# Row maxima of the third layer's windowed attention: 64 queries by 128 keys a matmul in place of 32 by 96

## The chip, the cores and the metric

One Trainium2 chip, one of its cores. The metric is the device time of one execution in microseconds (us), the median of the runs. The engines are named as the profile names them: PE does matmuls, PEld is its weight loads, DVE is VectorE, ACT is ScalarE, POOL is GpSimd, SP issues DMAs.

## What is computed

A stack of four transformer layers runs over x of 8 sequences by 512 tokens by 128 features. Every layer is a layer norm with an attention and a layer norm with a feed-forward part. The change lies in the attention of the third layer (L2 in the code), which has 16 heads of 8 features and a window:

```
idx = jnp.arange(S)
half = WINDOW_SIZE // 2                      # 32
mask = jnp.abs(idx[:, None] - idx[None, :]) <= half
scores = jnp.einsum('bhqd,bhkd->bhqk', Q, K) / SCALE
scores = jnp.where(mask[None, None], scores, -jnp.inf)
attn = jax.nn.softmax(scores, axis=-1)
```

A query sees itself, 32 keys before it and 32 after. The softmax needs the maximum of each row of masked scores.

## The kernel before

The four layers run as stages parted by barriers. The stage that matters here (`ORDER2`, some 560 to 1300 us of the span) holds the attention of layers L2 and L3 for all 8 sequences, interleaved. Every sequence b is cut into named pieces (`l2_q`, `l2_m0`, `l3_e4`, ...). The table `STEPS2` gives each piece a planned time on each engine, the plan of sequence b is moved by 74.5 b, and sorting by these times gives a fixed order of the pieces for each engine. At run time every engine goes through its list in order and waits on semaphores. So a late piece holds up all that stands behind it on its engine.

PSUM is used in units of two banks (128 partitions by 1024 floats). Three units are handed out in turn in this stage (`UNIT`); PE waits for `drained[u]` before it writes a unit again, and the reader waits for `filled[u]`, which the last matmul of the unit raises.

For the maxima of L2, piece `l2_m{t}` (t = 0 to 3, 128 queries each) fills two units (`half`, 8 heads each). Queries and keys are held as stacks of bf16 parts, so that a head pair's score has 64 rows to contract, in two copies k on partitions 0 to 63 and 64 to 127. The 128 queries of a unit are cut into four blocks of 32 (r), each of which goes to its own 32 columns of the array; each block sees the 96 keys that its window can touch. Per unit PE does

- 8 matmuls that write the mask (L854): a 64 by 32 unit matrix as weights, and the mask of 32 by 96 repeated for 4 heads as the moving side, 384 columns;
- 32 matmuls of scores (L862), added on top: weights 64 by 32 of Q2, 96 columns of K2.

DVE then reduces the unit (L1549), 128 rows of 8 heads by 96 keys, to 8 negated maxima. That makes 8 x 4 x 2 = 64 units in all. When the last pair of a sequence is reduced, POOL splits the maxima in three bf16 parts (`l2_n1`, L1943 to L1949), PE transposes them (`l2_n2`, L618), DVE copies them (L1566), and SP writes them by six DMAs into Q2, where the exponentials' matmuls (`l2_e`) pick them up.

The exponentials use the transposed form, 128 keys by 64 queries: 4 mask matmuls (L876) with a mask `mE` of 64 by 128, 16 score matmuls (L885), and an exponential on ACT (L1813).

The pieces around `l2_m` in the lists that the prediction speaks of: `l2f_o` of the same layer's feed-forward part (L923 on PE, L1084 on DVE, which adds into X), the layer norm statistics and norms (L1056, L1059, L1069 on DVE, L1901 and L1904 on POOL), the transposes `l2a_n` and `l3a_n` (L557), the projections `l2_q` and `l3_q` (L836, L837), the copy of transposed activations on ACT (L1645), L3's exponentials (L965, L980 on PE, L1821 on ACT) and maxima (L953, L1558), and the gathers and scatters of the experts' tokens on POOL (L2001, L1958), indirect DMAs of 128 rows each.

In PE's list, `l2_m0` stands between the feed-forward's up and down projections, `l2_m1` and `l2_m2` behind `l2f_o` with a piece of L3's exponentials between them, and `l2_m3` some 14 us later. The transposes `l3a_n` and `l2a_n` come right behind `l2_m2`, and then `l3_q`. With three units in turn, `l2a_n` takes the unit of `l2_m2`'s first half and `l3_q` that of its second.

Of the kernel before, what the change touches and what calls it, by code (L numbers as in the profile page):

```python
# [7 lines left out]
BF16 = mybir.dt.bfloat16  # L8
# [64 lines left out]
def bc(ap, axis, shape):  # L73
    return ap.unsqueeze(axis).broadcast_to(shape)
# [255 lines left out]
def build(nc, inp, out):  # L330
    with ExitStack() as ctx:
        def sb(name, shape, dt=F32):
            return ctx.enter_context(nc.sbuf_tensor(name, shape, dt))

        PE, V, A, G, S = nc.tensor, nc.vector, nc.scalar, nc.gpsimd, nc.sync
# [14 lines left out]
        Q2 = sb("Q2", [128, 8, T], BF16)  # L350
        K2 = sb("K2", [128, 8, 576], BF16)
# [19 lines left out]
        hb2 = sb("hb2", [128, 3, T])  # L371
        mx = [sb(f"mx{i}", [128, 2, 8, 4]) for i in range(2)]
        rden = sb("rden", [128, 4 * H])
        cb = sb("cb", [128, 864], BF16)
        rt = sb("rt", [128, 1024])
        xr = [sb(f"xr{i}", [128, 4, 132]) for i in range(3)]
        hota = sb("hota", [128, NT, 8])
# [116 lines left out]
        tcs = [tco[:, 2 * l, :, :] for l in range(2)]  # L494
        ots = [tco[:, 2 * l + 1, :, :] for l in range(2)]
        eye64 = cb[:, 128:192]
        mM = cb[:, 192:480].rearrange("p (v k) -> p v k", v=3)
        mE = cb[:, 480:864].rearrange("p (v k) -> p v k", v=3)
        QORD, KORD = [0, 0, 0, 1, 1, 2], [0, 1, 2, 0, 1, 0]
        STACK = [224, 224]  # L500

# [39 lines left out]
        def pe_program(e):  # L541
            e = Seat(e)
# [79 lines left out]
            for name, b in ORDER0["PE"]:  # L622
# [3 lines left out]
                elif name == "l0_q":  # L626
                    u, n, p = unit((name, b))
# [4 lines left out]
                elif name == "l0_kv":  # L632
                    u, n, p = unit((name, b))
                    xt = xt_of("l0a_n", b)
                    e.wait_ge(drained[u], n)
                    for t in range(4):
                        m = PE.matmul(p[:, 256 * t:256 * t + 256], xt[:, 128 * t:128 * t + 128], w("l0_kv"), start=True, stop=True)
                    m.then_inc(filled[u], 1)
                elif name == "l0_st":
                    u, n, p = unit((name, b))  # L640
                    e.wait_ge(drained_of(("l0_kv", b)), after(("l0_kv", b)))
                    e.wait_ge(drained[u], n)
                    for c in range(1, 8):
                        t, half = divmod(c, 2)
                        o = p[:, 128 * (c - 1):128 * c]
                        for tt in range(t):
                            m = PE.matmul(o, ktok[i][:, tt, :], v_dense(i, tt, 0, 128), start=(tt == 0), stop=(tt == t - 1 and not half))
                        if half:
                            m = PE.matmul(o, ktok[i][0:64, t, :], v_dense(i, t, 0, 64), start=(t == 0), stop=True)
                    m.then_inc(filled[u], 1)  # L650
                elif name in ("l0_sc0", "l0_sc1"):
                    r = int(name[5])
                    e.wait_ge(drained_of(("l0_q", b)), after(("l0_q", b)))
                    for half in range(2):
                        u, n, p = unit((name, b), half)
                        e.wait_ge(drained[u], n)
                    for pp in range(2):
                        for c in range(2):
                            at = 128 * (2 * r + pp) + 64 * c
                            for g in range(4):  # L660
                                u, n, p = unit((name, b), g // 2)
# [3 lines left out]
                                              tile_position=(32 * g, 64 * c), skip_group_check=True)  # L665
# [161 lines left out]
            for name, b in ORDER2["PE"]:  # L827
# [18 lines left out]
                elif name[:4] == "l2_m":  # L846
                    t = int(name[4])
                    for half in range(2):
                        u, n, p = unit((name, b), half)
                        e.wait_ge(drained[u], n)  # L850
                        for r in range(4):
                            v = 0 if t == 0 and r == 0 else (2 if t == 3 and r == 3 else 1)
                            for k in range(2):
                                PE.matmul(p[32 * r:32 * r + 32, 512 * k:512 * k + 384], eye64[64 * k:64 * k + 64, 0:32],  # L854
                                          bc(mM[64 * k:64 * k + 64, v, :], 1, [64, 4, 96]), start=True, stop=False,
                                          tile_position=(64 * k, 32 * r), skip_group_check=True)
                        e.wait_ge(stk[0], STACK[0] * (b + 1))
                        for s in range(4):
                            for r in range(4):
                                at = 128 * t + 32 * r  # L860
                                for k in range(2):
                                    m = PE.matmul(p[32 * r:32 * r + 32, 512 * k + 96 * s:512 * k + 96 * s + 96],  # L862
                                                  Q2[64 * k:64 * k + 64, 4 * half + s, at:at + 32], K2[64 * k:64 * k + 64, 4 * half + s, at:at + 96],
                                                  start=False, stop=True, tile_position=(64 * k, 32 * r), skip_group_check=True)
                        m.then_inc(filled[u], 1)
                elif name in ("l2_n2", "l3_n2"):
                    turn_max((name, b), 0 if name == "l2_n2" else 1)
# [165 lines left out]
        def dve_program(e):  # L1033
# [496 lines left out]
            for name, b in ORDER2["DVE"]:  # L1530
                if name == "l2_add":
                    e.wait_ge(sem["y1_in"], 64 * (b + 1))
                    e.wait_ge(*x_at[b])
                    for t in range(4):
                        m = V.scalar_tensor_tensor(out=X[:, 4 * b + t, :], in0=xr[0][:, t, 0:128], scalar=gate[:, 4 * b + t:4 * b + t + 1],
                                                   in1=X[:, 4 * b + t, :], op0=ALU.mult, op1=ALU.add)
                    m.then_inc(sem["mixed"], 1)
                    x_at[b] = (sem["mixed"], B + b + 1)
                elif name in ("l2a_s", "l2f_s", "l3a_s"):
                    ln_stats((name, b))  # L1540
                elif name in ("l2a_n", "l2f_n", "l3a_n"):
                    ln_norm((name, b))
                elif name[:4] == "l2_m":
                    t = int(name[4])
                    e.wait_ge(max_low[0], b)
                    for half in range(2):
                        u, n, p = unit((name, b), half)
                        e.wait_ge(filled[u], n + 1)
                        V.tensor_reduce(out=mx[0][:, :, 4 * half:4 * half + 4, t],  # L1549
                                        in_=p.rearrange("p (e n) -> p e n", e=2)[:, :, 0:384].rearrange("p e (s k) -> p e s k", s=4),  # L1550
                                        axis=AX.X, op=ALU.max, negate=True).then_inc(drained[u], 1)
                elif name[:4] == "l3_m":
                    t, s0, ns = MAX3[int(name[4:])]
                    nk = 128 * (t + 1)
                    u, n, p = unit((name, b))
                    e.wait_ge(max_low[1], b)
                    e.wait_ge(filled[u], n + 1)
                    V.tensor_reduce(out=mx[1][:, :, s0:s0 + ns, t],  # L1558
                                    in_=p.rearrange("p (e n) -> p e n", e=2)[:, :, 0:ns * nk].rearrange("p e (s k) -> p e s k", s=ns),
                                    axis=AX.X, op=ALU.max, negate=True).then_inc(drained[u], 1)  # L1560
                elif name in ("l2_n2", "l3_n2"):
                    l = int(name[1]) - 2
                    u, n, p = unit((name, b))
                    e.wait_ge(max_row[l], 96 * b)
                    e.wait_ge(filled[u], n + 1)
                    V.tensor_copy(mT[l][:, :, :].rearrange("p k q -> p (k q)"), p[0:64, 0:192].bitcast(BF16)).then_inc(drained[u], 1)  # L1566
                elif name[:4] in ("l2_t", "l3_t"):
                    out_t((name, b), int(name[1]) - 2, int(name[4]))
                elif name in ("l2_j", "l3_j"):
                    add_x4((name, b), b)  # L1570
                elif name in ("l2f_0", "l2f_1", "l2f_2"):
                    j = int(name[4])
                    u, n, p = unit((name, b))
                    e.wait_ge(sem["tanh"], 3 * b + j + 1)
                    own.end(V.scalar_tensor_tensor(out=hb2[:, j, :], in0=hb2[:, j, :], scalar=1.0, in1=p[:, 0:512], op0=ALU.add, op1=ALU.mult))
                    settled()
                    V.tensor_tensor(out=hb2[:, j, :], in0=p[:, 512:1024], in1=hb2[:, j, :], op=ALU.mult).then_inc(drained[u], 1)
                elif name == "l2f_o":
                    add_x4((name, b), b)
                elif name == "l3_q":  # L1580
                    rope((name, b), qks[1][0], ATT_SCALE)
                elif name == "l3_k":
                    rope((name, b), qks[1][1], 1.0)
                elif name[:2] == "l3":
                    tail(3, name, b)
# [613 lines left out]
def bits(a):  # L2199

    return (np.ascontiguousarray(a, np.float32).view(np.uint32) >> 16).astype(np.uint16)


def _consts():
# [23 lines left out]
    c["run0"], c["run1"], c["run3"] = row(4096 * np.arange(4) - 1), row(512 * np.arange(8) - 1), row(4096 * np.arange(8) - 1)  # L2228
    neg = lambda m: bits(np.where(m, 0.0, NEG))
    row = i[:, None] % 64  # L2230
    k2, kk = np.arange(96)[None, :], np.arange(128)[None, :]
    base = (k2 >= row) & (k2 <= row + 64)
    mM = np.stack([(base & seen) | (row >= 32) for seen in (k2 >= 32, k2 >= 0, k2 < 64)], 1)
    base = (kk >= row) & (kk <= row + 64)
    mE = np.stack([base & seen for seen in (kk >= 32, kk >= 0, kk < 96)], 1)
    cbf = np.concatenate([bits(np.eye(128)), bits(row == np.arange(64)[None, :]), neg(mM).reshape(128, -1), neg(mE).reshape(128, -1)], 1)
    tile, page = np.arange(T) // 128, np.arange(T) % 128 // 32
    seen = [(n, j) for n in range(4) for j in range(1, 4)]
    none, ones = np.zeros((1, T)), np.ones((3, T))
# [78 lines left out]
```

## Time and profile before

| | |
|---|---|
| runs | 1445.09, 1451.46, 1454.06 us; median 1451.46 |
| profiled execution | 1445.91 us, of which the span of instructions is 1444.1 us |
| PE | 1108.9 us busy (77%), 16860 matmuls |
| DVE | 823.0 us (57%), 2347 instructions |
| ACT | 569.5 us (39%), POOL 459.4 us (32%) |
| TensorE's granted clock, mean | 0.894 |

Busy time of PE counts matmuls whose ends are modelled and which overlap, so it isn't a distance from its peak. What a change in one piece is worth is read from the stretch in which the piece stands: which wait ends last there.

### The profile page before, as it was taken

To read this page: it belongs to the slowest core of one execution; us is meant where nothing else is said; L and a number is where in the kernel's file an instruction comes from. 1 tells how busy PE (TensorE), PEld (TensorE's weight loads), DVE (VectorE), ACT (ScalarE), POOL (GpSimd) and SP (SyncE) were. 2 spreads that over 40 slices of the span, in tenths; PEclk is the share of its full clock that TensorE was granted. 3 is DMA by queue.
4 is the path that set the end of the run, shared out by engine and by line. 5 is a ranking of instruction groups with operands and counts; after the bars stand their busy time and mean duration, and the time that the engine had idled before them with its cause. 6 is when DMAs were issued, how large, how long until landed. Compare 5 with 4: busy or idle time off the path is not lost.

```text
span 1444.1 us, 39308 instructions
## 1 busy us (share of the span) xinstructions
PE 1108.9 (77%) x16860; PEld 816.5 (57%) x16860; DVE 823.0 (57%) x2347; ACT 569.5 (39%) x991; POOL 459.4 (32%) x540
## 2 busy tenths in 40 slices
PE   5899937889874594677788887988888887762896
PEld 3677726777763373444455554655556564442785
DVE  6477764567775013346648576584857665733232
ACT  2133102445452131314264462736456462450342
POOL 3033331344464003222222313333141303112486
PEclk9899968999996797787899899999999999876998
DMA  9940014534140421112111120222122110102695
GB/s 375 411 161 18 18 59 150 182 102 128 36 146 24 109 59 53 46 42 59 44 47 47 49 63 19 56 57 62 47 57 56 33 36 11 52 18 80 149 231 113
DMA packets 86175, 126.57 MB, mean 88 GB/s; under 512 B 14577, under 2 KB 67186, under 8 KB 85586
## 3 DMA queue, kind: packets, MB, share of 16 engines
q1 hardware_dynamic: 69842, 107.93, 23.8%
q0 software_dynamic: 11936, 14.04, 4.3%
q8 instruction: 133, 2.18, 0.6%
q10 hardware_dynamic: 4224, 2.10, 0.5%
q14 instruction: 40, 0.33, 0.1%
HBM read 53.10 MB, written 44.97 MB: 68 GB/s over the span
## 4 chain that ended last, share of the span: by engine, by line
PE 27%; DVE 19%; ACT 8%; issue 4%; POOL 3%; DMA 2%; SPq 2%; another core or an unknown queue 1%; POOLq 0%; DVEq 0%; ACTq 0%
DVE mx L1558 9%; ACT MW L1821 5%; PE ps L1022 2%; PE ps L806 2%; PE ps L1008 2%; PE ps L923 2%; PE ps L820 2%; PE ps L914 2%; PE ps L980 1%; DVE mx L1549 1%; PE ps L836 1%; PE ps L915 1%; DVE bst L1056 1%; DVE X L1084 1%; PE ps L837 1%
## 5 line engine op out<-in xcount | busy, mean ns | idle before, releaser
L1558 DVE TENSOR_REDUCE mx<-ps 128x2 f32<-128x1024 f32 (+3 forms) x176 | 188.7, 1122 | 33.8 <-PE ps L953 33.7
L1821 ACT ACTIVATE MW<-ps 128x1024 f32<-128x1024 f32 x160 | 154.5, 1029 | 78.0 <-PE ps L965 77.8
L1958 POOL DMA_INDIRECT xs<-xr,sidu x96 | 95.8, 998 | 138.5 <-DVE sidu L1217 100.3
L1901 POOL TENSOR_SCALAR rst<-bmv 128x4 f32<-128x4 f32 x64 | 15.9, 248 | 305.1 <-DVE bmv L1059 304.3
L980 PE MATMUL ps<-MW,Vp 128*16 128x128 f32 x2560 | 87.1, 277 | 3.7 <-ACT MW L1821 3.5
L1982 POOL DMA_INDIRECT out_dram<-qf,toku x46 | 71.5, 1554 | 37.8 <-DVE toku L1613 29.3
L953 PE MATMUL ps<-K,Q 64*128 64x512 bf16 (+3 forms) x512 | 62.9, 320 | 22.4 <-DVE mx L1558 15.4
L1549 DVE TENSOR_REDUCE mx<-ps 128x8 f32<-128x768 f32 x64 | 58.0, 950 | 31.5 <-PE ps L862 22.9
L557 PE MATMUL ps<-W,xr 128*128 128x128 f32 x192 | 38.1, 333 | 48.9 <-DVE xr L1069 35.9
L1813 ACT ACTIVATE MW<-ps 128x1024 f32<-128x1024 f32 x64 | 63.5, 1027 | 26.9 <-PE ps L885 24.9
L980 PEld LDWEIGHTS ps<-MW,Vp 128*16 128x16 f32 x2560 | 63.7, 97 | 15.2 <-ACT MW L1821 4.8
L1645 ACT COPY XT<-ps 128x512 f32<-128x512 f32 x48 | 28.2, 587 | 105.7 <-PE ps L557 86.0
L965 PE MATMUL ps<-Q,K 64*128 64x128 bf16 x1280 | 59.4, 224 | 10.8 <-DMA Q<-mT 5.6
L2001 POOL DMA_INDIRECT xr<-ys,gidu x32 | 31.5, 984 | 90.2 <-SPq L2037 81.6
L557 PEld LDWEIGHTS ps<-W,xr 128*128 128x128 f32 x192 | 27.4, 175 | 55.0 <-issue 35.4
L1982 POOL DMA_INDIRECT ys<-xp,toku x38 | 37.6, 990 | 64.1 <-DVE toku L1406 55.1
L965 PEld LDWEIGHTS ps<-Q,K 64*128 64x128 bf16 x1280 | 39.4, 97 | 31.7 <-issue 11.8
L1056 DVE BATCH_NORM_STATS2 bst<-X 128x6 f32<-128x128 f32 x256 | 55.6, 281 | 1.4 <-DVEq L1041 0.2
L1880 ACT ACTIVATE MW<-ps,MW 128x256 f32<-128x256 f32 x92 | 37.2, 470 | 47.9 <-PE ps L1022 47.9
L1084 DVE TENSOR_TENSOR X<-ps,X 128x512 f32<-128x512 f32 x40 | 27.6, 691 | 42.7 <-PE ps L695 18.5
L862 PE MATMUL ps<-K,Q 64*32 64x96 bf16 x2048 | 36.8, 222 | 19.2 <-issue 10.0
L590 PE MATMUL ps<-W,tmpA 128*128 128x128 f32 x256 | 41.4, 290 | 12.9 <-DVE mx L1558 4.4
(347 smaller groups left out, 2695.7 us busy)
## 6 DMA issues: line engine op xcount, KB each, us to landing
xs<-hb SPq DMA_DIRECT2D x48, 528.0 KB, 14.3
MW<-l_moe_dram SPq DMA_DIRECT2D x19, 768.0 KB
MW<-l_moe_dram SPq DMA_DIRECT2D x23, 578.0 KB
Q<-spl SPq DMA_DIRECT2D x48, 128.0 KB
K<-spl SPq DMA_DIRECT2D x48, 128.0 KB
Q<-spm SPq DMA_DIRECT2D x48, 128.0 KB
K<-spm SPq DMA_DIRECT2D x48, 128.0 KB
MW<-l_moe_dram SPq DMA_DIRECT2D x16, 256.0 KB
```

What stands on the lines that cost most here:

```text
L557: m = PE.transpose(p[:, 128 * t:128 * t + 128], xr_of(key)[:, t, 0:128], ident)
L953: m = PE.matmul(p[:, o:o + nk], Q3[i][64 * k:64 * k + 64, s, 128 * t:nk], K3[i][64 * k:64 * k + 64, s, 0:nk], start=True, stop=True, tile_ ...
L965: m = PE.matmul(p[:, o:o + 128], K3[i][64 * k:64 * k + 64, 4 * half + s, 128 * kt:128 * kt + 128], Q3[i][64 * k:64 * k + 64, 4 * half + s, ...
L980: m = PE.matmul(ps[32 * j:32 * j + 16, 7, 128 * g:128 * g + 128], Vp[1][:, 4 * i + kt, h, :], P3[k % 2][:, col(h)[0] + 128 * col(h)[1]:col ...
L1056: own.end(V.bn_stats(out=bst[:, k, t, :], in_=X[:, 4 * b + t, :]))
L1084: V.tensor_tensor(out=xb, in0=p[:, 0:512], in1=xb, op=ALU.add).then_inc(drained[u], 1)
L1549: V.tensor_reduce(out=mx[0][:, :, 4 * half:4 * half + 4, t], in_=p.rearrange("p (e n) -> p e n", e=2)[:, :, 0:384].rearrange("p e (s k) -> ...
L1558: V.tensor_reduce(out=mx[1][:, :, s0:s0 + ns, t], in_=p.rearrange("p (e n) -> p e n", e=2)[:, :, 0:ns * nk].rearrange("p e (s k) -> p e s ...
L1813: A.activation(P2[t % 2][:, 1024 * half:1024 * half + 1024], p, ACT.Exp).then_inc(drained[u], 1)
L1821: A.activation(P3[k % 2][:, 1024 * half:1024 * half + 1024], p, ACT.Exp).then_inc(drained[u], 1)
L1958: G.indirect_dma_start(out=xs[L], out_offset=bass.IndirectOffsetOnAxis(ap=sidu[:, 4 * b + t:4 * b + t + 1], axis=0), in_=src[:, t, 0:128 i ...
L1982: G.indirect_dma_start(out=dst, out_offset=at, in_=y[:, v, :], in_offset=None, compute_op=how).then_inc(y_out[k], 16)
```

## The change

The third layer's row maxima are now made with blocks of 64 queries by 128 keys, of which there are two (c) in a unit in place of four. The mask is the one that the exponentials have already (`mE`), used from the other side; the mask `mM` and its 288 columns of the constant tile `cb` are gone. A unit has 4 mask matmuls of 512 columns (weights 64 by 64) and 16 score matmuls of 128 columns (weights 64 by 64). DVE's reduction reads all 1024 columns of the unit, 128 keys a head. The orders of the pieces, the waits, the units and the DMAs of the stage are the same.

```diff
--- before.py
+++ after.py
@@ -371,7 +371,7 @@
         hb2 = sb("hb2", [128, 3, T])
         mx = [sb(f"mx{i}", [128, 2, 8, 4]) for i in range(2)]
         rden = sb("rden", [128, 4 * H])
-        cb = sb("cb", [128, 864], BF16)
+        cb = sb("cb", [128, 576], BF16)
         rt = sb("rt", [128, 1024])
         xr = [sb(f"xr{i}", [128, 4, 132]) for i in range(3)]
         hota = sb("hota", [128, NT, 8])
@@ -494,8 +494,7 @@
         tcs = [tco[:, 2 * l, :, :] for l in range(2)]
         ots = [tco[:, 2 * l + 1, :, :] for l in range(2)]
         eye64 = cb[:, 128:192]
-        mM = cb[:, 192:480].rearrange("p (v k) -> p v k", v=3)
-        mE = cb[:, 480:864].rearrange("p (v k) -> p v k", v=3)
+        mE = cb[:, 192:576].rearrange("p (v k) -> p v k", v=3)
         QORD, KORD = [0, 0, 0, 1, 1, 2], [0, 1, 2, 0, 1, 0]
         STACK = [224, 224]
 
@@ -848,20 +847,20 @@
                     for half in range(2):
                         u, n, p = unit((name, b), half)
                         e.wait_ge(drained[u], n)
-                        for r in range(4):
-                            v = 0 if t == 0 and r == 0 else (2 if t == 3 and r == 3 else 1)
+                        for c in range(2):
+                            v = 0 if 2 * t + c == 0 else (2 if 2 * t + c == 7 else 1)
                             for k in range(2):
-                                PE.matmul(p[32 * r:32 * r + 32, 512 * k:512 * k + 384], eye64[64 * k:64 * k + 64, 0:32],
-                                          bc(mM[64 * k:64 * k + 64, v, :], 1, [64, 4, 96]), start=True, stop=False,
-                                          tile_position=(64 * k, 32 * r), skip_group_check=True)
+                                PE.matmul(p[64 * c:64 * c + 64, 512 * k:512 * k + 512], eye64[64 * k:64 * k + 64, :],
+                                          bc(mE[64 * k:64 * k + 64, v, :], 1, [64, 4, 128]), start=True, stop=False,
+                                          tile_position=(64 * k, 64 * c), skip_group_check=True)
                         e.wait_ge(stk[0], STACK[0] * (b + 1))
                         for s in range(4):
-                            for r in range(4):
-                                at = 128 * t + 32 * r
+                            for c in range(2):
+                                at = 128 * t + 64 * c
                                 for k in range(2):
-                                    m = PE.matmul(p[32 * r:32 * r + 32, 512 * k + 96 * s:512 * k + 96 * s + 96],
-                                                  Q2[64 * k:64 * k + 64, 4 * half + s, at:at + 32], K2[64 * k:64 * k + 64, 4 * half + s, at:at + 96],
-                                                  start=False, stop=True, tile_position=(64 * k, 32 * r), skip_group_check=True)
+                                    m = PE.matmul(p[64 * c:64 * c + 64, 512 * k + 128 * s:512 * k + 128 * s + 128],
+                                                  Q2[64 * k:64 * k + 64, 4 * half + s, at:at + 64], K2[64 * k:64 * k + 64, 4 * half + s, at:at + 128],
+                                                  start=False, stop=True, tile_position=(64 * k, 64 * c), skip_group_check=True)
                         m.then_inc(filled[u], 1)
                 elif name in ("l2_n2", "l3_n2"):
                     turn_max((name, b), 0 if name == "l2_n2" else 1)
@@ -1547,7 +1546,7 @@
                         u, n, p = unit((name, b), half)
                         e.wait_ge(filled[u], n + 1)
                         V.tensor_reduce(out=mx[0][:, :, 4 * half:4 * half + 4, t],
-                                        in_=p.rearrange("p (e n) -> p e n", e=2)[:, :, 0:384].rearrange("p e (s k) -> p e s k", s=4),
+                                        in_=p.rearrange("p (e s k) -> p e s k", e=2, s=4),
                                         axis=AX.X, op=ALU.max, negate=True).then_inc(drained[u], 1)
                 elif name[:4] == "l3_m":
                     t, s0, ns = MAX3[int(name[4:])]
@@ -2228,12 +2227,10 @@
     c["run0"], c["run1"], c["run3"] = row(4096 * np.arange(4) - 1), row(512 * np.arange(8) - 1), row(4096 * np.arange(8) - 1)
     neg = lambda m: bits(np.where(m, 0.0, NEG))
     row = i[:, None] % 64
-    k2, kk = np.arange(96)[None, :], np.arange(128)[None, :]
-    base = (k2 >= row) & (k2 <= row + 64)
-    mM = np.stack([(base & seen) | (row >= 32) for seen in (k2 >= 32, k2 >= 0, k2 < 64)], 1)
+    kk = np.arange(128)[None, :]
     base = (kk >= row) & (kk <= row + 64)
     mE = np.stack([base & seen for seen in (kk >= 32, kk >= 0, kk < 96)], 1)
-    cbf = np.concatenate([bits(np.eye(128)), bits(row == np.arange(64)[None, :]), neg(mM).reshape(128, -1), neg(mE).reshape(128, -1)], 1)
+    cbf = np.concatenate([bits(np.eye(128)), bits(row == np.arange(64)[None, :]), neg(mE).reshape(128, -1)], 1)
     tile, page = np.arange(T) // 128, np.arange(T) % 128 // 32
     seen = [(n, j) for n in range(4) for j in range(1, 4)]
     none, ones = np.zeros((1, T)), np.ones((3, T))
```

## Rows read from the trace of the kernel before

**Rows 1.** The page's part 4: the chain that ended last, by engine.

```profile
PE 27%; DVE 19%; ACT 8%; issue 4%; POOL 3%; DMA 2%; SPq 2%; another core or an unknown queue 1%; POOLq 0%; DVEq 0%; ACTq 0%
```

**Rows 2.** Lines by shape: count, busy us, mean ns, idle time before, releasers.

```profile
L1549 DVE TENSOR_REDUCE mx<-ps 128x8 f32<-128x768 f32 x64 | 58.0, 950 | 31.5 <-PE ps L862 22.9 <-remote 8.5
...
L862 PE MATMUL ps<-K,Q 64*32 64x96 bf16 x2048 | 36.8, 222 | 19.2 <-issue 10.0 <-DMA K<-spl 9.3
...
L854 PE MATMUL ps<-cb 64*32 64x384 bf16 x512 | 32.7, 367 | 13.1 <-issue 7.3 <-ACT MW L1821 2.2 <-DVE mx L1549 1.8
...
L876 PE MATMUL ps<-cb 64*128 64x256 bf16 x256 | 25.7, 280 | 7.1 <-DVE mx L1558 6.6
...
L1558 DVE TENSOR_REDUCE mx<-ps 128x8 f32<-128x1024 f32 x16 | 18.9, 1221 | 18.9 <-PE ps L953 18.9
```

**Rows 3.** Timeline of PE alone: two units of the exponentials (start, duration, what).

```profile
758.33 0.38 PE L876 MATMUL ps<-cb 64*128 64x256 bf16 x4
758.55 0.40 PE L885 MATMUL ps<-Q,K 64*128 64x64 bf16 x16
```

**Rows 4.** Timeline, all engines, first sequence.

```profile
584.45 5.28 DVE L1549 TENSOR_REDUCE mx<-ps 128x8 f32<-128x768 f32 x6 [5.90 <-remote]
...
590.69 1.82 DVE L1549 TENSOR_REDUCE mx<-ps 128x8 f32<-128x768 f32 x2
...
594.02 0.53 PE L618 MATMUL ps<-cb,msp 128*64 128x128 bf16 x3 [3.58 <-POOL msp L1949]
```

**Rows 5.** Timeline, all engines, second sequence, from 636 us.

```profile
639.15 1.79 DVE L1549 TENSOR_REDUCE mx<-ps 128x8 f32<-128x768 f32 x2
...
641.87 1.82 DVE L1549 TENSOR_REDUCE mx<-ps 128x8 f32<-128x768 f32 x2
...
643.55 2.07 PE L836 MATMUL ps<-tc,W 128*128 128x512 f32 x2 [0.88 <-DVE mx L1549]
```

**Rows 6.** Timeline, all engines, seventh sequence, POOL without gathers.

```profile
1056.04 0.69 DVE L1084 TENSOR_TENSOR X<-ps,X 128x512 f32<-128x512 f32 x1
...
1058.96 0.40 PE L965 MATMUL ps<-Q,K 64*128 64x128 bf16 x8 [0.19 <-DVE mx L1549]
...
1060.28 0.36 PE L854 MATMUL ps<-cb 64*32 64x384 bf16 x8
...
1060.45 0.46 PE L862 MATMUL ps<-K,Q 64*32 64x96 bf16 x32
...
1060.71 0.39 PE L854 MATMUL ps<-cb 64*32 64x384 bf16 x8
...
1060.98 1.82 DVE L1549 TENSOR_REDUCE mx<-ps 128x8 f32<-128x768 f32 x2 [0.19 <-PE ps L862]
...
1062.95 1.10 PE L836 MATMUL ps<-tc,W 128*128 128x512 f32 x2 [0.24 <-DVE mx L1549]
```

**Rows 7.** Timeline, all engines, sixth sequence, POOL with scatters, then gathers.

```profile
965.25 0.46 PE L862 MATMUL ps<-K,Q 64*32 64x96 bf16 x32
...
967.83 1.82 DVE L1549 TENSOR_REDUCE mx<-ps 128x8 f32<-128x768 f32 x2 [0.61 <-remote]
...
970.97 0.69 DVE L1084 TENSOR_TENSOR X<-ps,X 128x512 f32<-128x512 f32 x1 [0.29 <-PE ps L923]
...
974.60 1.09 POOL L2001 DMA_INDIRECT xr<-ys,gidu  x1 [0.19 <-issue]
...
976.65 0.26 PE L862 MATMUL ps<-K,Q 64*32 64x96 bf16 x6 [0.48 <-issue]
...
978.51 0.94 POOL L2001 DMA_INDIRECT xr<-ys,gidu  x1 [0.30 <-issue]
...
978.93 0.22 PE L862 MATMUL ps<-K,Q 64*32 64x96 bf16 x2 [0.51 <-issue]
...
980.63 1.82 DVE L1549 TENSOR_REDUCE mx<-ps 128x8 f32<-128x768 f32 x2 [4.92 <-PE ps L862]
...
982.80 0.50 PEld L836 LDWEIGHTS ps<-tc,W 128*128 128x128 f32 x2 [0.22 <-ACT tc L1645]
```

## The prediction

> **What bounds the kernel now.** I began with the chain that ended last, by engine: PE carries 27% of it, DVE 19%, and no engine carries it alone [rows 1]. So a gain on one engine can be eaten on the other, and that is the question here: the change takes work from PE and gives some to DVE. Next I read the lines by shape. The maxima's reduction L1549 runs 64 times, once per unit, and DVE waited 31.5 us in all before it, 22.9 of them for PE's score matmuls [rows 2]. PE itself stood idle before its two lines of this piece, L862 and L854, for 10.0 and 7.3 us that no semaphore explains ("issue") [rows 2]. These two waits look like room for a faster PE. The timelines then say where they lie, in three kinds of place.
>
> In the seventh sequence nothing disturbs PE. A unit's matmuls follow the last unit's by 0.43 us (1060.28 to 1060.71), DVE starts 0.07 us after the scores are done (1060.91 to 1060.98), and the projection L836 at 1062.95 waits for DVE's second reduction [rows 6]. In the sixth, POOL gathers rows from 974.60 to 979.45, and PE issues in bursts of some six matmuls with 0.48 to 0.51 us of idle between them; the third to fifth sequence have the same pattern, so there are four of these places [rows 7]. From L1084 to L836 it takes 11.83 us there (970.97 to 982.80) against 6.91 in the seventh (1056.04 to 1062.95) [rows 6, 7]: 4.9 us each, some 20 in all, is what the gathers cost. In the first two sequences, DVE works off reduction after reduction and PE waits for it [rows 4, 5].
>
> One thing in the sixth sequence decides my forecast. The scores of the first half were done at 979.15 (978.93 plus 0.22), but DVE started at 980.63, 1.5 us later; after the scatters, the scores ended at 965.71 and DVE, free 0.61 us before, started at 967.83 [rows 7]. In the undisturbed place the same step took 0.07 us [rows 6]. So while POOL makes indirect DMAs, it isn't only PE's issue that stalls: word that matmuls are done comes late too, and it comes soon after POOL is through. A PE with fewer instructions can't get round that.
>
> **The change part by part.**
>
> PE per unit: 8 masks and 32 scores become 4 and 16. What a unit of 64-column blocks takes, the trace doesn't show; the nearest rows are the exponentials' units, also 4 plus 16 matmuls on 64 rows. There the masks start 0.22 us ahead of the scores, and these take 0.40 including the last one's own 0.2 [rows 3]: about 0.43 us a unit. That is what the old unit takes (0.43) with twice the matmuls [rows 6]. The columns agree: each of four tiles gets 512 + 4 x 128 = 1024, as each of two tiles does in the exponentials, against 384 + 4 x 96 = 768 on each of eight before. I take no change. From below, if the time went by the count, a unit would take 0.22 and 64 units would give back 13.8 us; from above, if the two column blocks didn't run side by side, a unit would take 0.86, and 64 would cost 27.5 us. Both are rivals below.
>
> DVE per unit: 128 x 768 becomes 128 x 1024. The old reduction takes 950 ns on average; L3's over 8 x 128 takes 1221 [rows 2]. That is 0.27 us more, 64 x 0.27 = 17.3 us over all. What counts is where a reduction is waited for:
>
> 1. First sequence: eight reductions stand in a row (5.28 us for six, then 1.82 for two), and POOL's split and PE's transpose L618 wait for the last [rows 4]. All is on the path: 8 x 0.27 = +2.2 us.
> 2. Second sequence: L836 waits for DVE, which does two pairs before it [rows 5]: +1.1. The last pair of that sequence feeds the transpose as in the first: +0.5. Sum +1.6.
> 3. Third to sixth, gathers: PE's list is done sooner, but DVE hears of it when POOL is through, about 980.5. Two longer reductions (2.3 for 1.82) end at 982.8, just when L836 started before, at 982.80, then for ACT's copy [rows 7]. So DVE takes the place of PE and ACT, to about the same time. Since half the instructions have to be reported, word of the first half may come earlier by about one reduction; I take -0.5 each, -2.0. The bounds are -4.9 each, all that the gathers cost, and +0.5 for the two longer reductions.
> 4. First pair of a sequence, beside scatters: it is covered by the down projection that L1084 waits for; with 0.29 us of idle left before L1084 [rows 7], 0.54 more doesn't quite fit. +0.1 in five sequences, +0.5.
> 5. Seventh and eighth: L965 waits for the first reduction of `l2_m1` (0.19 us idle), then L836 for both of `l2_m2` [rows 6]. 0.27 + 0.54, less 0.1 that PE's own work covered: +0.7 each, +1.4.
>
> The pairs of `l2_m3` from the third sequence on are covered by L3's exponentials; without that cover each pair would cost 0.5. The constant tile is shorter by 128 x 288 x 2 bytes in one DMA at the start, which SP alone waits for, long before use: nothing. No other DMA is added or moved, and no piece is moved past another on SP's or POOL's queue.
>
> Sum: 2.2 + 1.6 - 2.0 + 0.5 + 1.4 = +3.7 us. The profiled execution took 1445.9, so its like would take 1449.6; the median of the runs is 5.5 above it, so the forecast is **1455 us**.
>
> **Rivals.**
>
> *The stalls go by the number of instructions.* If PE's stall is only a slow supply, halving the instructions halves the 4.9 us, and L836 comes 2.45 earlier in four places: -9.8, and +5.7 from points 1, 2, 4 and 5, so 1447. At its far end the whole 20 us go: 1437. For it: the idle time is PE's own ("issue"). Against it: the late start of DVE above. Its sign in the profile is L836 less than 10 us after L1084 in the sixth sequence.
>
> *DVE becomes the bound.* Slower: all 64 reductions land on the path, 17.3 us, and nothing comes back at the gathers: 1469. It decides if `l2_m3`'s and the first pairs lose their cover, that is if DVE is still busy when PE reaches L965 or L923. For it: DVE is waited for in all the rows of [rows 4 to 6]; against: DVE has idle time before the first pairs and at `l2_m2` [rows 7]. The Trainium skill, page "TensorEngine Tiling (Array Packing)", section "PSUM Bottleneck", speaks for this one: tiling speeds up TensorE but not the reading of PSUM, which may become the bottleneck. By that rule the change would be a loss everywhere and not at three places.
>
> *PE goes by the count of matmuls.* Then the 13.8 us above come back, less 5.7: 1443. Against it: 32 score matmuls take 0.46 us with the last one's 0.2 [rows 6], 8 ns apiece, and the exponentials take as long with half the number. The Trainium skill, page "TensorE: Matmul & The Clock Gate", section "Wait — 56ns, not 53.3ns?", gives a floor of about 25 ns between starts of matmuls; an estimate by that page is 20 x 25 ns x 64 = 32 us saved. The 8 ns of this trace, with tiles side by side, don't agree with such a floor.
>
> *The column blocks don't run side by side*: +27.5 us, 1479 with the rest. Against it: four blocks of 32 columns do.
>
> **Numbers.** Chances: forecast 0.56, stalls by count 0.26, DVE the bound 0.09, PE by count 0.05, blocks one after the other 0.04. The forecast's own range is 1449 to 1462, by point 3's bounds taken at two of the four places and some 2 us either way for PE. With the centre of the second case and the better half of the third, the range for 8 in 10 is 1441 to 1466. A measurement of this kernel can tell about 1% (14.5 us) from no change. Faster by more needs the far ends of two rivals: 0.07. Slower by more needs DVE as the bound throughout or serial blocks: 0.10. Within 1%: 0.83.
>
> **What would show it.** L1549 at 1.22 us on average; a unit of `l2_m` 0.43 us after the last in the seventh sequence; L836 then 7.6 us after L1084 (was 6.91), released by DVE; in the sixth sequence about 11.3 to 12 (was 11.83), with L1549 still starting about one us after POOL's last gather ends, and PE's idle time before L862 and L854 shorter. The prediction fails if DVE starts as soon as PE is done beside the gathers, or if DVE's longer reductions show up before L923 and L965 in all sequences.

## The result, and the profile after

The changed kernel takes 1456.49 us (median of 20 runs, 1447.84 to 1463.24), against 1450.07 for the kernel before (20 runs, 1443.43 to 1457.55, on the same chip). The ratio is 1.0045, 95% interval [1.0025, 1.0066]: 6.5 us slower, between 3.6 and 9.6.

The profiled execution took 1463.02 us, 17 more than that of before, which is too much to be the change. From DVE's first reduction of this piece (584.45 before [rows 4], 590.89 now) one sees that 6.4 us of it arose ahead of it, 5.8 of them ahead of the first changed matmul (572.5 and 578.3). From that reduction to the eighth sequence's projection it took 556.8 us before and 562.2 after, 5.4 more; the other 5.3 lie behind, where this profile of the kernel before is the shortest of all eight (302.8 us, for 306.4 to 309.2 in the others). So totals are compared below over all runs of a kernel, by the ratio and its interval, and traces by distances between instructions.

The chain that ended last, of the kernel after, by engine and then by line:

```profile
PE 23%; DVE 22%; ACT 8%; issue 4%; DMA 3%; POOL 3%; SPq 2%; another core or an unknown queue 1%; POOLq 0%; DVEq 0%; ACTq 0%
DVE mx L1557 9%; ACT MW L1820 5%; DVE mx L1548 3%; PE ps L805 2%; PE ps L1021 2%; DMA MW<-l_moe_dram 2%; PE ps L819 2%; PE ps L979 2%; PE ps L835 1%; PE ps L1007 1%; PE ps L913 1%; DVE xr L1068 1%; DVE bst L1055 1%; PE ps L836 1%
```

PE gave 4 points away and DVE took 3 [rows 1]. From the diff onward every line number is one less than before: the reduction is L1548, the masks L853, the scores L861, the projection L835, the add ahead of it L1083. The lines by shape, after (count, busy us, mean ns, idle time before and its releasers), answer to [rows 2]:

```profile
L1548 DVE TENSOR_REDUCE mx<-ps 128x8 f32<-128x1024 f32 x64 | 74.9, 1215 | 28.9 <-remote 24.4 <-PE ps L861 4.4
L964 PE MATMUL ps<-Q,K 64*128 64x128 bf16 x1280 | 58.9, 222 | 15.2 <-DVE mx L1548 7.0 <-DMA Q<-mT 5.6 <-ACT MW L1820 2.1
...
L861 PE MATMUL ps<-K,Q 64*64 64x128 bf16 x1024 | 33.1, 233 | 19.3 <-DMA K<-spl 9.8 <-issue 9.5
L853 PE MATMUL ps<-cb 64*64 64x512 bf16 x256 | 29.6, 427 | 10.8 <-DVE X L1083 4.1 <-ACT MW L1820 2.7 <-DVE mx L1548 2.5
```

The reduction takes 1215 ns for 950: 16.9 us more busy time, as forecast. PE has half the matmuls, but its unexplained idle time ahead of the scores fell only from 10.0 to 9.5 us, and DVE's idle time from 31.5 to 28.9. The "issue" in front of the masks (7.3) is no longer among that line's three longest waits; instead PE waits there, and at L964, for DVE.

The timeline of the eighth sequence after, where POOL makes no gathers (start, us, engine, line, count, idle time before with its releaser), is the counterpart of [rows 6]:

```profile
1143.76 0.94 PE L922 MATMUL ps<-W,hb 128*128 128x128 f32 x7
...
1144.40 1.10 DVE L1068 TENSOR_SCALAR xr<-X,bmv,rst 128x128 f32<-128x128 f32 x4
...
1145.42 0.68 DVE L1083 TENSOR_TENSOR X<-ps,X 128x512 f32<-128x512 f32 x1
...
1148.59 0.40 PE L964 MATMUL ps<-Q,K 64*128 64x128 bf16 x8 [1.03 <-DVE mx L1548]
...
1149.91 0.41 PE L853 MATMUL ps<-cb 64*64 64x512 bf16 x4
...
1150.15 0.39 PE L861 MATMUL ps<-K,Q 64*64 64x128 bf16 x16
...
1150.38 0.39 PE L853 MATMUL ps<-cb 64*64 64x512 bf16 x4
...
1150.60 2.35 DVE L1548 TENSOR_REDUCE mx<-ps 128x8 f32<-128x1024 f32 x2
...
1153.10 1.10 PE L835 MATMUL ps<-tc,W 128*128 128x512 f32 x2 [0.51 <-DVE mx L1548]
```

A unit follows the last by 0.47 us (1149.91 to 1150.38) where 40 instructions took 0.43 [rows 6]. The wait for DVE ahead of L964 is 1.03 us, for 0.19, and the projection comes 7.68 us after the add (6.90 before), released by DVE. The add itself is late too: the down projection's matmuls (L922) ended at 1144.70, but DVE, with the longer first pair in front, was at L1068 until the add began at 1145.42, 0.72 us later. Before, the add followed the matmuls by 0.04 us.

The sixth sequence after, with POOL's gathers (L2000), is the counterpart of [rows 7]:

```profile
977.74 0.68 DVE L1083 TENSOR_TENSOR X<-ps,X 128x512 f32<-128x512 f32 x1
...
980.91 0.40 PE L964 MATMUL ps<-Q,K 64*128 64x128 bf16 x8 [0.61 <-DVE mx L1548]
...
981.36 1.09 POOL L2000 DMA_INDIRECT xr<-ys,gidu  x1 [0.19 <-issue]
...
982.47 0.46 PE L861 MATMUL ps<-K,Q 64*64 64x128 bf16 x12
...
983.39 0.27 PE L861 MATMUL ps<-K,Q 64*64 64x128 bf16 x4 [0.47 <-issue]
...
985.27 0.95 POOL L2000 DMA_INDIRECT xr<-ys,gidu  x1 [0.30 <-issue]
...
987.12 0.34 PE L861 MATMUL ps<-K,Q 64*64 64x128 bf16 x4 [1.10 <-issue]
...
987.26 2.36 DVE L1548 TENSOR_REDUCE mx<-ps 128x8 f32<-128x1024 f32 x2 [4.21 <-remote]
...
989.76 2.05 PE L835 MATMUL ps<-tc,W 128*128 128x512 f32 x2
```

The first half's scores are done at 983.66 (983.39 plus 0.27), 1.4 us after that unit began. DVE starts on them at 987.26, 3.6 us later, and 1.04 us after POOL's last gather ends (985.27 plus 0.95). Before, the same wait was 1.5 us. PE was done earlier, 5.9 us after the add for 8.2, and DVE began at much the same time, 9.5 us after it for 9.7; then two reductions take 2.36 us. From add to projection it is 12.02 us, for 11.83.

In the seventh sequence the same distance grew to 9.08 us, more than the forecast 7.6. The table by stretches of the kernel after shows a lower clock there (length, busy time and count of PE, PEld, DVE, ACT and POOL, then the granted clock, then DMA):

```profile
1066.00:1067.00 1.00, 0.51 (x24) 0.25 (x12) 1.00 (x5) 0.45 (x1) 0.45 (x2) 1.00 0.07 16
1067.00:1068.00 1.00, 0.46 (x9) 0.27 (x9) 1.00 (x2) 0.58 (x1) 0.81 (x1) 0.84 0.00 0
1068.00:1069.00 1.00, 1.00 (x22) 0.80 (x24) 1.00 (x3) 0.90 (x1) 0.00 (x0) 0.50 0.00 0
...
1070.00:1071.00 1.00, 1.00 (x24) 0.62 (x24) 0.05 (x1) 0.56 (x1) 0.00 (x0) 0.50 0.00 0
1071.00:1072.00 1.00, 1.00 (x24) 0.64 (x16) 1.00 (x1) 0.00 (x0) 0.00 (x0) 0.96 0.00 0
```

PE, half idle for two microseconds while it waited for DVE, was granted 0.50 of its clock (1.2 GHz) from about 1068 to 1071. In the eighth sequence the same wait of 1.03 us was followed by no such fall, nor in the two experiments that have the long reduction and this wait (7.70 and 7.68 us). So 1.4 of the 5.4 us go to this one execution.

### The profile page after: what moved, and what is told of

It is laid out like the page before. It is cut to its first block, busy times and chain, and to the rows that moved or that the text cites. A ratio compares the mean times of both kernels' runs of the same rounds, so it can differ in the third digit from the quotient of the medians.

```text
span 1461.2 us, 36748 instructions
## 1 busy us (share of the span) xinstructions
PE 1117.1 (76%) x15580; PEld 816.6 (56%) x15580; DVE 838.8 (57%) x2347; ACT 570.7 (39%) x991; POOL 460.2 (31%) x540
## 4 chain that ended last, share of the span: by engine, by line
PE 23%; DVE 22%; ACT 8%; issue 4%; DMA 3%; POOL 3%; SPq 2%; another core or an unknown queue 1%; POOLq 0%; DVEq 0%; ACTq 0%
DVE mx L1557 9%; ACT MW L1820 5%; DVE mx L1548 3%; PE ps L805 2%; PE ps L1021 2%; DMA MW<-l_moe_dram 2%; PE ps L819 2%; PE ps L979 2%; PE ps L835 1%; PE ps L1007 1%; PE ps L913 1%; DVE xr L1068 1%; DVE bst L1055 1%; PE ps L836 1%
## 5 line engine op out<-in xcount | busy, mean ns | idle before, releaser
L1548 DVE TENSOR_REDUCE mx<-ps 128x8 f32<-128x1024 f32 x64 | 74.9, 1215 | 28.9 <-remote 24.4
L964 PE MATMUL ps<-Q,K 64*128 64x128 bf16 x1280 | 58.9, 222 | 15.2 <-DVE mx L1548 7.0
L2000 POOL DMA_INDIRECT xr<-ys,gidu x32 | 31.5, 984 | 91.0 <-SPq L2036 82.4
L964 PEld LDWEIGHTS ps<-Q,K 64*128 64x128 bf16 x1280 | 39.0, 96 | 36.5 <-issue 11.0
L1083 DVE TENSOR_TENSOR X<-ps,X 128x512 f32<-128x512 f32 x40 | 27.5, 689 | 44.5 <-PE ps L694 19.2
L1021 PE MATMUL ps<-tmpA,MW 128*128 128x256 f32 x184 | 48.2, 408 | 4.2 <-DMA MW<-l_moe_dram 3.0
L1903 POOL TENSOR_TENSOR rst<-rst,npow 128x4 f32<-128x4 f32 x48 | 49.9, 1040 | 4.0
## 6 DMA issues: line engine op xcount, KB each, us to landing
xs<-hb SPq DMA_DIRECT2D x48, 528.0 KB, 13.8
```

What stands on the lines that cost most here:

```text
L964: m = PE.matmul(p[:, o:o + 128], K3[i][64 * k:64 * k + 64, 4 * half + s, 128 * kt:128 * kt + 128], Q3[i][64 * k:64 * k + 64, 4 * half + s, ...
L1021: m = PE.matmul(p[:, 256 * jj:256 * jj + 256], wt_[:, 128 * j:128 * j + 128], xsT[s % 2], start=True, stop=True)
L1548: V.tensor_reduce(out=mx[0][:, :, 4 * half:4 * half + 4, t], in_=p.rearrange("p (e s k) -> p e s k", e=2, s=4), axis=AX.X, op=ALU.max, neg ...
```

## The experiments

The theory, W: beside the gathers DVE starts late whatever PE does, so the smaller count of matmuls buys little there, and the longer reduction costs where it is waited for. The rivals are those on record. For every kernel the table gives the time from the add (L1084, after L1083) to the projection (L836, after L835), in us, from its own profile; it is the quantity that the expectations speak of.

| kernel | 2nd | 3rd | 4th | 5th | 6th | 7th | 8th |
|---|---|---|---|---|---|---|---|
| before | 6.34 | 12.01 | 11.97 | 12.00 | 11.83 | 6.91 | 6.90 |
| after | 6.67 | 10.92 | 12.01 | 12.02 | 12.02 | 9.08 | 7.68 |
| new PE alone | 6.17 | 10.43 | 11.37 | 11.27 | 11.37 | 6.89 | 6.89 |
| new DVE alone | 8.52 | 11.89 | 12.10 | 12.01 | 12.13 | 7.70 | 7.69 |
| before, gathers later | 6.13 | 6.56 | 6.90 | 6.90 | 6.90 | 6.90 | 6.91 |
| after, gathers later | 7.11 | 6.84 | 7.67 | 7.68 | 7.68 | 7.68 | 7.68 |
| new PE alone, gathers later | 6.58 | 6.57 | 6.89 | 6.88 | 6.89 | 6.89 | 6.89 |
| DVE shorter | 6.11 | 11.51 | 11.53 | 11.51 | 11.47 | 6.83 | 6.29 |

### New PE alone

The kernel after, but DVE reads 96 of each 128 columns:

```diff
-  in_=p.rearrange("p (e s k) -> p e s k", e=2, s=4),
+  in_=p.rearrange("p (e s k) -> p e s k", e=2, s=4)[:, :, :, 0:96],
```

> The changed PE side (64 by 128 blocks), but DVE reduces only the first 96 of each head's 128 keys, 768 columns as before; the maxima of the other 32 keys are left out. Theory W (word of done matmuls comes only when POOL is through with its gathers, so PE's saving is worth nothing there, and the loss is DVE's longer reductions): the loss goes, and little comes back: 0.997 to 1.001 of the time before, L836 11 to 12 us after L1084 in the third to sixth sequence, 6.9 in the seventh and eighth. Rival S (PE's stalls beside the gathers go by the number of instructions, and DVE's cost hid the gain): 0.993 or below, L836 about 9.4 us after L1084 in the third to sixth.

Measured: 1439.82 us against 1443.47, ratio 0.9978 [0.9957, 0.9999], 3.2 us faster. The sixth sequence in its timeline:

```profile
966.17 1.09 POOL L2000 DMA_INDIRECT xr<-ys,gidu  x1 [0.19 <-issue]
...
967.02 0.67 PE L861 MATMUL ps<-K,Q 64*64 64x128 bf16 x16
...
968.90 0.30 PE L861 MATMUL ps<-K,Q 64*64 64x128 bf16 x5 [0.27 <-issue]
...
969.63 0.28 PE L861 MATMUL ps<-K,Q 64*64 64x128 bf16 x5 [0.43 <-issue]
...
970.08 0.94 POOL L2000 DMA_INDIRECT xr<-ys,gidu  x1 [0.30 <-issue]
970.39 0.32 PE L861 MATMUL ps<-K,Q 64*64 64x128 bf16 x2 [0.48 <-issue]
...
971.92 1.82 DVE L1548 TENSOR_REDUCE mx<-ps 128x8 f32<-128x768 f32 x2 [4.63 <-remote]
```

The first half's scores ended at 967.69, the second's at 970.71, the last gather at 971.02; DVE began both at 971.92. The four gather places gave 1.58, 0.60, 0.73 and 0.46 us, 3.4 together, about what this kernel gained in all; the seventh and eighth gave 0.02 and 0.01. So the saving was small, but not nothing, and the third place (10.43) lies below W's 11 to 12. Both rivals by which a smaller count should pay, at the stalls (9.4 us for the distance, 0.993) or on PE everywhere (13.8 us), fall with this run.

### New DVE alone

The kernel before, but DVE reads 1024 columns, as four overlapping stretches of 128 in each bank:

```diff
-  in_=p.rearrange("p (e n) -> p e n", e=2)[:, :, 0:384].rearrange("p e (s k) -> p e s k", s=4),
+  in_=bass.AP(tensor=p.tensor, offset=p.offset, ap=[list(p.ap[0]), [512, 2], [85, 4], [1, 128]]),
```

> PE as before (32 by 96 blocks); DVE's reduction reads 128 columns a head, 85 apart, so that it covers 1024 within the 768 that are written (the maxima are then over a mix of neighbouring heads). Theory W: the whole loss of the change and about 2 us more: +5.7 to +8 us, 1.004 to 1.0055 of the time before. Rival S: the PE saving of some 10 us isn't there, so +15 us, 1.010.

Measured: 1453.68 us against 1443.47, ratio 1.0065 [1.0036, 1.0094], 9.4 us slower (5.2 to 13.6). That is above W's range, which lies inside the interval; S's 15 us lie outside, if not by much. The parts add up: 9.4 for DVE less 3.2 for PE is 6.2, and the change measured 6.5, though each is known to some 3 or 4 us only. In the trace the first sequence's reductions take 2.13 us more, the second's projection comes 2.18 later after its add (8.52 for 6.34), the gather places together 0.3, the seventh and eighth 0.79 each. That is 6.2 of the 8.6 us by which the stretch from the first reduction to the eighth projection grew in this profile (556.8 to 565.4); the other 2.4 are the sum over the seven stretches from a projection to the next add (477.05 to 479.42 us together), which moved by -1.7 to +2.1 one by one.

The 2.18 in the second sequence are not only the length of the reductions. The longer first pair pushed the transposes (L557) into POOL's gathers, and there ACT's copy, which the projection waits for, began 1.7 us after the transposes had ended (641.83 plus 0.81), while the last gather still ran:

```profile
641.83 0.81 PE L557 MATMUL ps<-W,xp 128*128 128x128 f32 x4 [1.54 <-DVE xp L1069]
...
644.01 0.94 POOL L2001 DMA_INDIRECT xr<-ys,gidu  x1 [0.30 <-issue]
...
644.37 0.58 ACT L1645 COPY tc<-ps 128x512 f32<-128x512 f32 x1 [12.36 <-remote]
...
645.00 1.22 PE L836 MATMUL ps<-tc,W 128*128 128x512 f32 x1 [2.37 <-ACT tc L1645]
```

The sixth sequence of this kernel also corrects W in one point:

```profile
979.42 0.94 POOL L2001 DMA_INDIRECT xr<-ys,gidu  x1 [0.31 <-issue]
...
981.19 0.29 PE L862 MATMUL ps<-K,Q 64*32 64x96 bf16 x4 [1.19 <-issue]
...
981.51 2.36 DVE L1549 TENSOR_REDUCE mx<-ps 128x8 f32<-128x1024 f32 x2 [4.31 <-PE ps L862]
```

Here PE itself made the first half's last scores only at 981.19 to 981.48, 0.8 us after the last gather ended (980.36), and DVE began 0.03 us behind them; the third to fifth are alike. So DVE wasn't told late in this kernel: PE's own stall ended last. What all kernels with gathers there have in common is that DVE begins only about 1 us after the last gather, whichever is held up longer, PE's issue or DVE's own start.

### Gathers later, with the kernel before and the kernel after

POOL's gathers for a sequence wait until PE has made the transposes, just ahead of the projection, of the fourth layer (`l3a_n`) three sequences earlier. Both kernels get the same two lines:

```diff
+  if b > 2:
+      e.wait_ge(filled_of(("l3a_n", b - 3)), after(("l3a_n", b - 3)))
```

> The kernel before with one wait more: from the fourth on, POOL's gather waits until PE has done the transposes l3a_n that stand behind l2_m2, so no gather runs beside l2_m2. Theory W and rival S alike: L836 comes about 7 us after L1084 in the third to sixth sequence in place of 11.9, 4.9 us each, some 20 in all: 0.986 of the time before; under W, DVE starts within 0.1 us of the end of L862 there. Rival P (the gathers are not the cause, or they cost as much in their new place, beside L836 and POOL's rope additions): 0.997 to 1.003.

> The changed kernel with the same wait. Theory W: with the gathers out of the way DVE's longer reductions bound all six later sequences, L836 7.6 to 7.8 us after L1084: slower than late_before by 2.2 + 1.6 + 0.5 + 6 x 0.7 = 8.5 us, 0.992 of the time before. Rival S: the PE saving has nothing left to save, but PE is the bound: within 3 us of late_before.

Measured: before with gathers later 1420.81 us, ratio 0.9839 [0.9812, 0.9867]; after with gathers later 1425.00, ratio 0.9869 [0.9839, 0.9899]. The former has the lowest median of the kernels here that compute everything, and is clearly faster than the kernels before and after; the interval of after with gathers later overlaps its own. Its timeline at the place where the gathers used to lie:

```profile
952.23 0.46 PE L862 MATMUL ps<-K,Q 64*32 64x96 bf16 x32
...
952.65 0.46 PE L862 MATMUL ps<-K,Q 64*32 64x96 bf16 x32
952.75 1.82 DVE L1549 TENSOR_REDUCE mx<-ps 128x8 f32<-128x768 f32 x2 [0.19 <-PE ps L862]
...
954.50 1.09 POOL L2003 DMA_INDIRECT xr<-ys,gidu  x1 [3.25 <-PE ps L557]
...
954.72 1.10 PE L836 MATMUL ps<-tc,W 128*128 128x512 f32 x2 [0.24 <-DVE mx L1549]
```

PE has no gap, DVE starts 0.06 us after the first half's scores are done, and the distance is 6.90 us like in the undisturbed sequences. The same place in the kernel after with gathers later:

```profile
953.23 0.39 PE L861 MATMUL ps<-K,Q 64*64 64x128 bf16 x16
...
953.67 0.39 PE L861 MATMUL ps<-K,Q 64*64 64x128 bf16 x16
953.68 2.35 DVE L1548 TENSOR_REDUCE mx<-ps 128x8 f32<-128x1024 f32 x2
...
956.18 1.10 PE L835 MATMUL ps<-tc,W 128*128 128x512 f32 x2 [0.50 <-DVE mx L1548]
```

Here DVE works from 953.68 to 956.03 and PE waits for it: 0.77 to 0.78 us more in each of five sequences. The two lines of wait took 22.7 us off the kernel before, and in its trace the four distances 3rd to 6th fell by 20.6 together (47.81 to 27.26 us). Nearly all of this lies ahead of DVE's start, which came 9.7 us after the add and now comes 4.9 after it. Rival P falls. The difference between the two kernels came out at 4.2 us by medians, where W had expected 8.5 (0.992, outside the interval) and S less than 3. The two intervals overlap, so this total doesn't decide between W and S. The distances do: S has no place for the 0.77 us in each sequence, for which PE waits for DVE. By the traces the difference is 4.8, from the first reduction to the eighth projection. Of these, the first sequence costs 2.1 and the seven distances 5.1; the stretches from a projection to the next add give 2.5 back (473.2 us with the old blocks, 470.7 with the new).

### New PE alone, gathers later

The kernel after with both edits above (96 of 128 columns read, gathers later).

> The changed PE side with late gathers, and DVE reduces the first 96 of each head's 128 keys (the other 32 are left out of the maxima). With no gather beside l2_m2, theory W says that a unit of 20 matmuls takes PE as long as one of 40, so the PE part alone is worth nothing here: L836 6.9 us after L1084 in all later sequences, the same time as late_before within 3 us, 0.982 to 0.987 of the time before. Rival C (PE goes by the count of matmuls): up to 13.8 us less than late_before, 0.975.

Measured: 1414.12 us against 1443.71, ratio 0.9807 [0.9763, 0.9851]. W's range lies inside that interval and C's 0.975 just outside, but the value itself is below W's range: by medians this kernel is 6.7 us faster than before with gathers later, where at most 3 was expected. The distances are 6.88 to 6.89 from the fourth sequence on, as with 40 instructions a unit: where nothing stalls PE, half the count buys nothing at this place. In the profiles the gain lies elsewhere, in the stretches from a projection to the next add (473.2 to 464.8 us). The largest part, 3.6 us, is in the first of them (41.15 to 37.53), where the mean granted clock was 0.85 without the new PE and 0.94 with it. How much of the gain is owed to the new PE isn't shown.

### DVE shorter

The kernel before, with DVE reading 64 of each 96 columns:

```diff
-  [:, :, 0:384].rearrange("p e (s k) -> p e s k", s=4),
+  [:, :, 0:384].rearrange("p e (s k) -> p e s k", s=4)[:, :, :, 0:64],
```

> PE as before; DVE reduces the first 64 of each head's 96 keys, 512 columns, 0.27 us less each (the maxima of 32 keys are left out). If the loss goes with the length of the reductions at the places where they are waited for, this kernel gains about what dve_alone loses, less where PE or ACT is next: -4 to -8 us, 0.9945 to 0.997. If DVE alone had little to do with it, 1.000.

A miss: 1444.26 us against 1443.71, ratio 0.9994 [0.9968, 1.0019], where 4 to 8 us less were expected; the interval leaves room for 4.6 at most. The reduction by shape in this kernel:

```profile
L1549 DVE TENSOR_REDUCE mx<-ps 128x8 f32<-128x512 f32 x64 | 41.2, 683 | 31.3 <-remote 27.6 <-PE ps L862 3.5
```

It takes 683 ns for 950 and saves 17 us of busy time. In its profile the first sequence gives back 2.0 us (11.82 to 9.84 from the first reduction to the projection), as much as the longer reduction costs there. Beside the gathers DVE still starts 0.9 us after POOL's last one, and the four distances fall by 0.36 to 0.50 each, 1.8 together; in the seventh and eighth sequences they fall by 0.08 and 0.61, for the 0.79 that the longer reduction costs, since the projection then waits for ACT's copy. With 0.23 in the second sequence that is 4.7 us, at the edge of the interval. So in the last two sequences 0.27 us more is paid in full and 0.27 us less is given back in part; in the first the two are alike. Whether the total is as one-sided as it looks isn't shown.

## Why the prediction was right

The direction, the main reason (longer reductions where they are waited for, and little for PE's saving) and the range held: forecast +3.7 us on the profiled execution, measured +6.5 [3.6, 9.6]; 1455 for 1456.5. That the two times lie so close is partly luck: the three runs that the forecast started from were 1.4 us above the median of 20, and the forecast effect was 2.8 us too small. Within the sum, errors of both signs met. By its steps:

**PE per unit, no change:** nearly. 0.46 to 0.47 us for 0.43. The gap between 40 and 20 instructions that a count would make didn't appear, with gathers later or in the undisturbed places. The Trainium skill gives a floor of about 25 ns between starts (page "TensorE: Matmul & The Clock Gate", section "Wait — 56ns, not 53.3ns?"), and by an estimate from it a unit of 40 would have taken twice as long as one of 20. Here the one of 20 is the longer by 0.03 to 0.04 us.

**1, first sequence, +2.2:** right, 2.13, with the new PE (11.82 to 13.95 us) or the old.

**2, second sequence, +1.6:** mis-sized, since a row was misread. The step had the projection wait for DVE's two pairs. But in [rows 5] the second pair ended at 643.69 (641.87 plus 1.82), and the projection had begun at 643.55; what ended just ahead of it was ACT's copy of the transposes (first line: before; the others: after):

```profile
642.91 0.58 ACT L1645 COPY tc<-ps 128x512 f32<-128x512 f32 x1 [10.18 <-PE ps L557]
...
650.55 2.34 DVE L1548 TENSOR_REDUCE mx<-ps 128x8 f32<-128x1024 f32 x2
...
651.38 0.59 ACT L1644 COPY tc<-ps 128x512 f32<-128x512 f32 x1 [10.52 <-PE ps L556]
...
652.01 1.22 PE L835 MATMUL ps<-tc,W 128*128 128x512 f32 x1 [0.68 <-ACT tc L1644]
```

Only the first pair lies ahead of the transposes. It moved them by 0.54 us (from 4.80 to 5.34 after the add), ACT's copy followed them 0.2 us faster than before, and the projection came 0.33 later in place of 1.1. The +0.5 for the last pair can't be told apart from the rest of its stretch.

**3, gather places, -0.5 each:** the mechanism was right in the main and the size wrong. The four distances changed by -1.09, +0.04, +0.02 and +0.19, together -0.8 and not -2.0. I had argued that word of the first half would come earlier by about one reduction. It doesn't: DVE began both halves back to back, about 1 us behind POOL's last gather, and then its two longer reductions took what PE had saved (new PE alone -3.4, new DVE alone +0.3, both together -0.8). The -1.09 is the third place, which is not like the others: of the two transposes behind `l2_m2` one is missing there, the projection starts before DVE's second reduction ends (10.92 and 11.89 us after the add), and the mean granted clock from the unit's start to the projection was 1.00 after, for 0.78 before. In the other three, PE's saving and DVE's loss came to next to nothing together. The rival of stalls by count wanted 10 us or less in the sixth and met 12.

**4, beside scatters, +0.5:** right in kind and too small. The add came 0.04 us after the down projection's last matmul in every sequence from the second on before; after, it came later than that by 0.16, 1.01, 0.16, 0.73 and 0.68 us in the fourth to eighth, 2.7 together, and with the new DVE alone by 0.13 to 0.16 each, 0.8 together. How much of this reaches the total is not shown: the stretches in which it lies, from a projection to the next add, grew by only 0.8 us in all (477.05 to 477.86), and moved by -2.2 to +2.6 one by one.

**5, seventh and eighth, +0.7 each:** right, 0.77 to 0.79 in every undisturbed place, released by DVE as forecast.

**DVE as the bound throughout**, the rival on the slower side, would have cost 17.3 us. The new DVE alone cost 9.4 (13.6 at most): part of the longer reductions was covered. The Trainium skill's rule (page "TensorEngine Tiling (Array Packing)", section "PSUM Bottleneck") has the right sign wherever POOL is out of the way. With gathers later, from the fourth sequence on, the bigger blocks gain nothing before the projection and lose 0.77 us of reading per sequence. At the gathers the reading was hidden behind a wait that the rule doesn't know.

What remains open: how a gather holds up PE's issue and DVE's start isn't shown, only that it does, nor whether DVE's word of the matmuls or its own next instruction comes late. And the profile of the new PE alone is 2.1 us shorter in the stretches from a projection to the next add (477.05 to 474.92). All of it lies between the second projection and the third add (69.03 to 66.90), and there two kernels with the old PE are shorter as well (67.31 with the new DVE alone, 66.52 with DVE shorter). In these four profiles the mean granted clock of that stretch was 0.78, 0.80, 0.82 and 0.85. So this saving can't be put down to the new PE.

## What to carry to other kernels

Halving the instructions of an engine need not shorten its work (0.46 us a unit for 0.43 here), and where a stall beside another engine's DMAs holds up the reader as well, an earlier end buys little: before costing such an edit, compare when the producer finishes with when the consumer starts, in a disturbed and an undisturbed place. If the consumer starts at the end of something else, that something is the lever; here two lines that moved the gathers took 23 us off, and the re-tiling added 6.5. And check by the ends of the rows, not by the engine named, which instruction a wait really ended with: the second sequence was misread in this way.

## What the runs showed of the hardware

While POOL makes indirect DMAs, PE issued in bursts, 2 to 6 matmuls with their loads per 0.7 us, with 0.3 to 0.5 us of idle between and 1.1 to 1.2 before the last, whether a unit has 40 matmuls or 20 (new PE alone, 968.90, 969.63, 970.39; new DVE alone, 981.19). In the third to sixth sequence of every kernel with gathers there, DVE started 0.8 to 1.2 us after POOL's last gather. With the new PE alone the scores had then been done for 4.2 us; with the new DVE alone they had only just been made. ACT was held up too: its copy in the second sequence of that kernel began 1.7 us late. Together this cost 5 us a place. It isn't an effect of profiling: the unprofiled times fell by 1.6% when the gathers moved.

The granted clock was 0.50 (1.2 GHz) for 3.4 us behind the sixth place's gathers before (980.60 to 984.00), where PE had been issuing in bursts, and four transposes (L557) took 1.11 us for the 0.66 of the seventh. With gathers later it was 1.00 at that place (952.05 to 954.72). Since DVE's start alone moved by 4.7 us, the clock is the smaller part of the 5.
